# Attention steps resequenced on three engines, with the normalised rows formed on ScalarE

**Profiler page.** How to read it: one execution, slowest core, us unless ns; L and a number is a source line. 1 busy time by engine, 2 the same in 40 slices (tenths; PEclk the granted TensorE clock), 3 DMA queues, 4 the chain that set the end, 5 groups by cost and what they waited for, 6 DMA issues and landing times.

```text
span 749.0 us, 17409 instructions
## 1 busy us (share of the span) xinstructions
PE 642.5 (86%) x5255; PEld 549.0 (73%) x5255; DVE 457.3 (61%) x1242; ACT 459.0 (61%) x879; POOL 303.5 (41%) x389
## 2 busy tenths in 40 slices
PE   4688879889787799996979999999999979999910
PEld 3576767677675587984858899899989968899800
DVE  4598797887985663443446444444444446778666
ACT  2666755656654583743617666667656636978972
POOL 4000443443526522455753455334445742544150
PEclk9999999989988899998989999999999999999965
DMA  7176346353354332111112221222111592534267
GB/s 253 59 253 197 99 157 174 109 169 114 114 171 170 104 102 65 52 37 58 38 50 86 87 86 48 75 80 81 49 44 59 118 221 60 86 85 73 44 167 170
DMA packets 46600, 79.88 MB, mean 107 GB/s; under 512 B 17905, under 2 KB 31538, under 8 KB 46130
## 3 DMA queue, kind: packets, MB, share of 16 engines
q1 hardware_dynamic: 33954, 47.17, 20.3%
q0 software_dynamic: 12560, 31.60, 17.8%
HBM read 48.96 MB, written 29.78 MB: 105 GB/s over the span
## 4 chain that ended last, share of the span: by engine, by line
PE 55%; DVE 18%; issue 9%; ACT 8%; DMA 4%; another core or an unknown queue 3%; POOL 1%; ACTq 1%; DVEq 0%; SPq 0%; POOLq 0%
PE banks L467 14%; PE banks L469 14%; PE banks L468 14%; PE banks L813 4%; DVE st L1452 3%; ACT X L1345 2%; PE banks L862 2%; DVE W L1598 2%; ACT W L1227 2%; PE banks L953 2%; DMA X<-y_rows 2%; DMA stage<-y_rows 1%; PE banks L897 1%; PE banks L854 1%
## 5 line engine op out<-in xcount | busy, mean ns | idle before, releaser
L1345 ACT ACTIVATE X<-banks,b1T,tab 128x256 f32<-128x256 f32 x312 | 157.0, 552 | 142.3 <-PE banks L469 91.7
L1790 DVE SCALAR_TENSOR_TENSOR stage<-X,tab,stage 128x512 f16<-128x512 f32 x156 | 115.5, 750 | 116.3 <-ACT stage L1350 81.3
L467 PE MATMUL banks<-X,W 128*128 128x256 f16 x624 | 174.0, 279 | 12.3 <-DVE X L1797 8.8
L468 PE MATMUL banks<-X,W 128*128 128x256 f16 x624 | 173.9, 279 | 4.3 <-issue 4.3
L728 POOL DMA_INDIRECT y_rows<-X,tb x78 | 87.6, 1123 | 221.1 <-DVE X L1813 202.1
L469 PE MATMUL banks<-X,W 128*128 128x256 f16 x624 | 173.9, 279 | 1.6 <-issue 1.5
L469 PE MATMUL banks<-W,stage 128*128 x624 | 170.1, 273 | 1.4 <-issue 1.3
L467 PE MATMUL banks<-W,stage 128*128 x624 | 170.1, 273 | 1.2 <-DVE stage L1790 0.7
L468 PE MATMUL banks<-W,stage 128*128 x624 | 170.1, 273 | 1.1 <-issue 1.1
L1350 ACT ACTIVATE stage<-X,tab 128x512 f16<-128x512 f32 x156 | 112.6, 722 | 11.5 <-ACT X L1345 7.5
L721 POOL DMA_INDIRECT X<-xf_rows,tb x78 | 90.7, 1163 | 35.5 <-issue 26.3
(11 more groups left out here) (273 smaller groups left out, 991.9 us busy)
## 6 DMA issues: line engine op xcount, KB each, us to landing
stage<-in_L_ffn_W SPq DMA_DIRECT2D x16, 1024.0 KB
X<-in_L_attn_x SPq DMA_DIRECT2D x8, 512.0 KB
out<-X SPq DMA_DIRECT2D x8, 512.0 KB
xf_rows<-zone SPq DMA_DIRECT2D x8, 512.0 KB
u_rows<-b2b SPq DMA_DIRECT2D x8, 512.0 KB
X<-y_rows POOLq DMA_DIRECT2D x8, 512.0 KB, 12.9
away<-W SPq DMA_DIRECT2D x1, 2048.0 KB, 10.8
W<-away SPq DMA_DIRECT2D x1, 2048.0 KB, 8.5
```

Of the source, the lines that this page charges most:

```text
L467: pe.matmul(o, lh, rh, start=first, stop=False)
L468: pe.matmul(o, lh, rl, start=False, stop=False)
L1345: a.activation(h32[:, m % 2, r * BT:(r + 1) * BT], PS[m][:, r * BT:(r + 1) * BT], ACT.Gelu, bias=b1T[:, bass.ds(e * NH + 2 * m + r, 1)], s ...
L1790: v.scalar_tensor_tensor(o[1], src, tab[:, 1, bass.ds(e, 1)], o[0], ALU.mult, ALU.subtract).then_inc(h_low, 1)
```

**Starting point.**

| what | value |
|---|---|
| median of 3 runs | 752.95 us (751.67 to 755.3) |
| profiled execution, its own time | 750.76 us |
| its span | 749.0 us |
| TensorE busy (PE) | 642.5 us, 86% |
| VectorE busy (DVE) | 457.3 us, 61% |
| ScalarE busy (ACT) | 459.0 us, 61% |
| GpSimd busy (POOL) | 303.5 us, 41% |

**Task.**

```python
# attention, per sequence
Q = x @ Wq.T + bq; K = x @ Wk.T + bk; V = x @ Wv.T + bv
Q = transpose(l2_norm(Q)); K = l2_norm(K)        # norms over the tokens
tailor_sum = 1.0 / (L + einsum('bnc,bc->bn', Q, sum(K, -1) + EPS))
matrix = einsum('bmn,bcn->bmc', K, V)
matrix_sum = sum(V, -1)[:, :, None] + einsum('bnm,bmc->bcn', Q, matrix)
attn = x + gamma * matrix_sum * tailor_sum[:, None, :]
# experts, per token
probs = softmax(flat @ gate_W); top 2, weights renormalised
out = 0.5 * gelu(flat @ shared_W + shared_b)
for e in range(8):
    out += combine[:, e] * (gelu(flat @ W1[e] + b1[e]) @ W2[e] + b2[e])
out = layernorm(out) * gamma + beta
# the whole
x = x + layernorm(attn(layernorm(x)))
x = x + layernorm(experts(layernorm(x)))
```

**Change tried.** It alters the sequence of the stages in `step` on TensorE, ScalarE and VectorE. The entering sequence's Gram product now stands behind the key norms, the cosines and the expert totals. The rows `xs` are formed on ScalarE as `x * cf + mid`, where VectorE formed them as `(x - mid) * cf`; `mid` is computed accordingly, in two operations instead of one. The roots of the query norms become a stage of their own. The transposes of the leaving sequence and their copies swap order, as do the first two row tiles of the shared expert.

```diff
-        LEAVE = (0, 1, 3, 2)
+        LEAVE = (1, 0, 3, 2)
...
 # TensorE, step
-                if entering is not None:
-                    grams(entering)
                 if mixing is not None:
                     key_norms(mixing)
                     cosines(mixing)
                 if i is not None:
                     totals(i)
-                if leaving is not None:
-                    turn_xf(leaving, 1)
-                    turn_xf(leaving, 0)
+                if entering is not None:
+                    grams(entering)
                 if mixing is not None:
                     mix(mixing)
                 if leaving is not None:
+                    turn_xf(leaving, 0)
+                    turn_xf(leaving, 1)
                     for n in range(3):
                         shared(leaving, n)
...
 # ScalarE
+            def enter(b):
+                a.wait_ge(enter_factor, 3 * (b + 1))
+                a.wait_ge(gram_ps, b)
+                a.wait_ge(x_turned, NF * b)
+                settle(a)
+                for t in range(T):
+                    a.activation(xs[:, t, :], x_tile(b, t), ACT.Identity, bias=mid[:, t:t + 1], scale=cf[:, 0, t:t + 1]).then_inc(xs_ready, 1)
...
                 if i is not None:
                     w2_square(i)
+                if mixing is not None:
+                    xT_out(mixing, 1)
+                    uk_out(mixing)
+                if entering is not None:
+                    enter(entering)
                 if leaving is not None:
                     spread(1, z_dev, (z_mean, T * (leaving + 1)), 2, 1.0)
                 if mixing is not None:
-                    xT_out(mixing, 1)
-                    uk_out(mixing)
                     uq_out(mixing)
                 if placing is not None:
                     counts_out(placing)
+                if mixing is not None:
+                    norms(mixing)
                 if i is not None:
                     w1_square(i)
+                if mixing is not None:
+                    q_roots(mixing)
+                if i is not None:
+                    totals_out(i)
                 if leaving is not None:
                     spread(2, x1_dev, (x1_mean, T * (leaving + 1)), 0, 1.0 / SX / SX)
-                if entering is not None:
-                    gram_out(entering)
-                if mixing is not None:
-                    norms(mixing)
-                if leaving is not None:
-                    xf_high(leaving)
                 if mixing is not None:
                     cosines_out(mixing)
                 if i is not None:
-                    totals_out(i)
+                    expert_scales(i)
+                if leaving is not None:
+                    xf_high(leaving)
+                if entering is not None:
+                    gram_out(entering)
                 if i is not None:
-                    expert_scales(i)
+                    w2_highs(i)
                 if leaving is not None:
                     xfT_out(leaving)
                 if i is not None:
-                    w2_highs(i)
+                    w1_highs(i)
                 if leaving is not None:
                     shared_out(leaving, 0)
-                    shared_out(leaving, 1)
                 if mixing is not None:
                     mix_scale(mixing)
                 if leaving is not None:
+                    shared_out(leaving, 1)
                     shared_out(leaving, 2)
-                if i is not None:
-                    w1_highs(i)
+                if entering is not None:
+                    xT_out(entering, 0)
                 if leaving is not None:
                     shared_out(leaving, 3)
-                if entering is not None:
-                    xT_out(entering, 0)
...
 # VectorE
-            def enter(b):
...
-                    v.tensor_scalar(xs[:, t, :], x_tile(b, t), mid[:, t:t + 1], cf[:, 0, t:t + 1], ALU.subtract, ALU.mult).then_inc(xs_ready, 1)
...
                     attended(leaving)
-                if entering is not None:
-                    enter(entering)
+                if mixing is not None:
+                    products(mixing)
                 if leaving is not None:
                     residual(leaving)
                 if mixing is not None:
-                    products(mixing)
+                    query_norms(mixing)
                 if leaving is not None:
                     x1_stats(leaving)
                 if mixing is not None:
-                    query_norms(mixing)
+                    inverses(mixing)
+                if i is not None:
+                    expert_bounds(i)
                 if leaving is not None:
                     leave(leaving)
+                if i is not None:
+                    expert_tables(i)
                 if mixing is not None:
-                    inverses(mixing)
                     tailor_factors(mixing)
                 if leaving is not None:
                     xf_low(leaving)
-                if i is not None:
-                    expert_bounds(i)
+                if mixing is not None:
+                    mix_out(mixing)
+                    tailor(mixing)
                 if leaving is not None:
                     xfT_out(leaving)
                 if i is not None:
-                    expert_tables(i)
-                if mixing is not None:
-                    if s == B - 2:
-                        first_chosen()
-                    tailor(mixing)
-                    mix_out(mixing)
-                if i is not None:
                     w2_lows(i)
+                    w1_lows(i)
                 if mixing is not None:
                     mixT_out(mixing)
-                if i is not None:
-                    w1_lows(i)
+                if s == B - 2:
+                    first_chosen()
```

More of the change, by code:

```diff
@@ L996, in last_step @@
                 turn_mix(b)
+                turn_xf(b - 1, 0)
                 turn_xf(b - 1, 1)
-                turn_xf(b - 1, 0)
                 attend(b)
@@ L1147, in norms, with q_roots @@
                 a.activation(kn[:, NF:2 * NF], SMALL_PS[:, NORM_AT:NORM_AT + NF], ACT.Sqrt).then_inc(norms_ready, 1)
+            def q_roots(b):
                 a.wait_ge(q_norms, NF * (b + 1))
@@ L1174, in xfT_out @@
             def xfT_out(b):
-                a.wait_ge(xf_turned, 2 * b + 2)
+                a.wait_ge(xf_turned, 2 * b + (1 if b < B - 1 else 2))
                 a.wait_ge(shared_ps, T * b)
@@ L1318, in last_step @@
                 norms(b)
+                q_roots(b)
                 spread(2, x1_dev, (x1_mean, T * b), 0, 1.0 / SX / SX)
@@ L1463, in enter_factors @@
                 v.reciprocal(cf[:, 0, :], sd[:, 0, :]).then_inc(enter_factor, 1)
-                v.scalar_tensor_tensor(mid[:, :], sd[:, 0, :], -KAPPA, mv[:, 0, :, 0], ALU.mult, ALU.add).then_inc(enter_factor, 1)
-            def enter(b):
[L1467 to L1470, removed]
-                    v.tensor_scalar(xs[:, t, :], x_tile(b, t), mid[:, t:t + 1], cf[:, 0, t:t + 1], ALU.subtract, ALU.mult).then_inc(xs_ready, 1)
+                v.wait_ge(enter_factor, 3 * b + 1)
+                v.scalar_tensor_tensor(mid[:, :], mv[:, 0, :, 0], -1.0, cf[:, 0, :], ALU.mult, ALU.mult).then_inc(enter_factor, 1)
+                v.wait_ge(enter_factor, 3 * b + 2)
+                v.tensor_scalar(mid[:, :], mid[:, :], KAPPA, None, ALU.add).then_inc(enter_factor, 1)
             def products(b):
@@ L1548, in xfT_out @@
             def xfT_out(b):
-                v.wait_ge(xf_turned, 2 * b + 1)
+                v.wait_ge(xf_turned, 2 * b + (2 if b < B - 1 else 1))
                 v.wait_ge(shared_ps, T * b)
```

**Estimate beforehand.** The prediction placed the effect in the attention steps' chain between TensorE and VectorE: 1.0 us gained per step, times seven, or 7 us, less about 0.5 us at the start, giving 746.5 us, range 738 to 756 us.

**Outcome.** Run time went up by 1.9%.

The changed kernel took 768.75 us as the median of 10 runs (763.94 to 774.22), against 754.37 us for the kernel before (750.53 to 758.96). The ratio is 1.0187 with an interval of 1.0146 to 1.0228: about 14 us slower, where I had forecast 7 us faster. The profiled execution took 765.31 us, with a span of 763.6 us.

The account below looks back on a forecast made before the run.

Parts of the forecast that it names:

- a stage of the start that I priced at 0.5 us: At the start, ScalarE forms the first rows more slowly than VectorE, which takes about 0.5 us off the gain.
- slow Gram products: In the old attention steps, the Gram product's 16 matmuls take 5.41 or 6.76 us, where about 3.8 us was expected.
- The new order fills most of the old wait: In each step, key norms, cosines and totals ahead of the Gram product fill most of TensorE's 2.4 us wait for rows.
- 1.0 us less per step: Expected partial gain in each attention step, times seven, or 7 us.
- TensorE waits some 2 us for the totals: In each step, totals need W1's squares, 1.93 us on ScalarE, now behind the rows, so TensorE waits some 2 us.
- ScalarE's price: In each step, forming four row tiles takes ScalarE about 1.8 us and relieves VectorE of 1.35 us.
- the expert blocks do not change: After the attention steps, nothing in the expert blocks changes; they only begin earlier.
- The other side, 760 us: Rows and W1 squares in series delay the Gram product 1 us in seven steps; slower by over 0.5%: chance 0.18.

**Why the prediction was wrong.**

**The main cause that the runs isolate is a stage of the start that I priced at 0.5 us: the rows of the first sequence.** It is about half of the loss. The prediction took ScalarE's slower row operation as the whole cost there. In fact the first rows also moved behind another stage in ScalarE's sequence, the copy of the turned weights, which waits for TensorE. The first Gram product began at 14.13 us instead of 10.83, with TensorE idle for 3.12 us, and the first weigh at 26.22 instead of 22.06 us. With only these rows put ahead of the copy, the ratio to the kernel before fell from 1.0187 to 1.0052 (1.0008 to 1.0095), and with only these rows on ScalarE behind the copy in the old kernel it rose to 1.0073 (1.0043 to 1.0103). Undone it gives back about 10 us (6 to 15 by the two intervals), done alone it costs 5.5 us (3 to 8), and the whole loss is 14 us; a further kernel with the first rows ahead and the mix of step 0 in the old order came to 1.0102 (1.0054 to 1.015), by which about 6 us came back. The start is then some 5 to 10 us of the 14.

**The other 4 to 8 us come with the new sequence of the steps, and there it is TensorE's clock.** The prediction read slow Gram products in the old kernel, but did not ask where the new sequence would put the slow stretches. In the profiled executions TensorE's idle time in steps 1 to 6 did not grow (24.6 us before, 23.4 after), but the same matmuls were busy for 151.40 us instead of 143.74, at a mean granted clock of 0.90 instead of 0.94. In five profiled executions with the new sequence (the changed kernel; all rows back on VectorE; the first rows ahead of the copy, with and without the old order of the mix in step 0; the counts ahead of the rows) steps 1 to 6 took 172.1 to 177.8 us at a clock of 0.87 to 0.93; in two with the old sequence they took 168.3 and 169.2 us at 0.94 and 0.95. Step 0 belongs here in part: with all rows back on VectorE, and so no idle time at the start, it still took 26.65 us, against 22.21 in the kernel before and 28.52 in the changed one. Step 0 of the changed kernel began at a granted clock of 0.50 (1.2 GHz), where the old one had 1.00, and its first eight matmuls (weigh) took 3.75 us instead of 1.97. By the Trainium skill (TensorE: Matmul & The Clock Gate, section "What's actually happening"), the clock is set by how busy TensorE has been recently, and has two values. The trace agrees as to the values: its records of the granted clock hold only 0.50 and 1.00. That the idle time ahead of the first Gram product brings this low clock is not shown: with the first rows ahead of the copy it was 0.71 us and the eight matmuls took 3.75 us all the same, and with ScalarE's square of W2 moved back it was 3.12 us and they took 1.97 us. The clock also spreads the times of one and the same kernel: executions of the changed kernel at a mean clock of 0.930 and 0.932 took 762.86 and 763.94 us, those at 0.920 took 769.5 and 772.45 us.

**"The new order fills most of the old wait" failed.** I had expected 1.0 us less per step. The wait of 2.4 us ahead of the Gram product did vanish, but the key norms, which then came first, wait for the copy of the expert counts, since both write the same PSUM bank. That dependency stands in the code and I left it out. In the kernel before, the Gram product stood between the counts and the key norms and covered this wait; it showed once, with 2.3 us, in the last step, where there is no Gram product. TensorE waited 14.9 us ahead of the key norms in the steps, after 11.8 us ahead of the Gram product before; the cosines took over the slow clock; steps 1 to 6 took 174.77 us instead of 168.32. Taking the counts ahead of the rows on ScalarE changed nothing (769.09 us): the wait kept 2.2 us in five of six steps and another came ahead of the totals. With the start mended the kernel was still 4 to 8 us slower (ratios 1.0052 and 1.0102) where these steps were to gain 7 us. Against the forecast this step is the larger miss.

**"TensorE waits some 2 us for the totals" was mis-sized.** In the changed kernel the wait came in two steps, 2.5 us in all. When ScalarE's square of W2 was put just ahead of that of W1, it came six times with 15.8 us in all, and the time rose to 777.39 us; so late squares do hold the totals, but in the changed kernel the loss is not there.

**ScalarE's price was about right, and the later rows cost nothing that the runs can tell.** Four tiles took 2.07 us there, against 1.8 us forecast and 1.35 us on VectorE. By the Trainium skill (VectorE: DVE Perf Modes, "Mode 2×_2P — use both read ports for one tensor"), VectorE runs such a one-tensor operation at double rate even in fp32 when it stays in SBUF. The trace of the kernel before agrees: a one-tensor operation with one per-row scalar on 256 fp32 columns took 0.35 us from SBUF (L1813) and 0.48 us from PSUM (L1766). Yet with all rows back on VectorE and the new sequence kept, the kernel took 759.86 us (ratio 1.005), about the same as with the first rows alone moved ahead (761.71 us, 1.0052). So no cost of the later rows on ScalarE can be told from these runs.

**That the expert blocks do not change was right, but they shifted the other way.** From the first block's copy to the end it was 502.56 us before and 503.57 us after; that copy began at 260.03 us instead of 246.44.

**The other side, 760 us, was named with the wrong cause.** It had the rows and the squares of W1 in series on ScalarE, in seven steps. Steps 1 to 6 did lose 6.45 us, near the 7 us of that case, but by luck: with the rows off ScalarE they took 176.52 us, no less. The rest of the way to 768.75 us came from the start, where no step had been counted.

What stays open: with the start mended, 4 to 8 us (ratios 1.0052, 1.0008 to 1.0095, and 1.0102, 1.0054 to 1.015) remain. They come with the new sequence and its lower clock, and no run tells which of its moves brings that clock. Putting the mix of step 0 back in the old order did not bring them back, and no run put the Gram product back between the counts and the key norms.

**What to carry to other kernels.**

A stage that moves to another engine also moves behind everything that stands ahead of it in that engine's fixed sequence; look at the first pass through the loop by itself, where the stage ahead may wait for something that the old engine did not wait for. Filling a wait with later work gains only if that work is ready, so follow its semaphores to the end, those of shared banks too. Compare busy time as well as idle time: in steps 1 to 6 TensorE's idle time fell from 24.6 to 23.4 us, and the steps still took 6.45 us longer, as the same matmuls ran at a mean clock of 0.90 instead of 0.94.

**What the runs showed of the hardware that I had not expected.**

A group of count matmuls, which the trace shows as 0.5 us long, followed by a ScalarE copy and a matmul into the same bank, kept TensorE waiting for at least 2.2 us in five of six steps, even with the copy put ahead of the rows, where ScalarE was idle from the start of the group. There the copy began 1.87 us or more after the recorded end of the last matmul. In the first of the six steps it began 0.14 us after, and TensorE waited 0.49 us. So a wait that the profile puts down to another engine need not shrink when that engine's order changes; why it was short once is not shown.
